# Query tiles kept in SBUF beside the running sums, instead of one load per unit

### What is the reference?

```python
w_phys = (silu(rbf @ w1 + b1) @ w2 + b2) * cutoff[:, None]
msg_phys = xn[col] * w_phys
Q, K, V = (xn @ wq + bq), (xn @ wk + bk), (xn @ wv + bv)      # each (n, NH, HD)
q_e, k_e, v_e = (Q[row], K[col], V[col])
scores = sum(q_e * k_e, axis=-1) / sqrt(HD) * cutoff[:, None]
attn = softmax(scores, axis=1)                                 # over the heads
combined = msg_phys + gate * (attn[..., None] * v_e).reshape(-1, H)
aggr = segment_sum(combined, row, num_segments=n)
return x + aggr @ wo + bo
```

### What was edited?

`aggr` gets two rows more. All query tiles are loaded into it once, tile b in row b + 2, in two transfers: eight tiles ahead of the records, the other 90 behind the first eight record loads. TensorE reads the query of a unit from there, with a second register load per turn for the buckets one unit ahead. Rows 0 and 1 are cleared at the start; ahead of each copy into row b, ScalarE clears row b + 1. The clears of the whole array by GpSimd and VectorE, the query loads per unit and SyncE's register loads are gone. Each bucket has at least one unit now.

```diff
-        aggr = sb("aggr", [P, BUCKETS, H], F32)
+        aggr = sb("aggr", [P, BUCKETS + QLAG, H], F32)
...
-            link(dve.tensor_scalar(units_i[:], kv_ps[:, 0:BUCKETS], float(UNIT - 1), None, ALU.add))
+            link(dve.tensor_scalar(units_i[:], kv_ps[:, 0:BUCKETS], 1.0, float(UNIT - 1), ALU.max, ALU.add))
...
-            bucket_of = [None] * DEPTH
+            sp.dma_start(aggr[:, QLAG:QLAG + DEPTH, :], q_v[:, 0:DEPTH, :]).then_inc(q_in[0], 16)
...
-                if not first:
-                    sp.wait_ge(s["qe_done"], u - (DEPTH - 1))
-                sp.dma_start(qt[:, k], q_v[bass.ds(bucket_of[k], 1)].rearrange("a p f -> p (a f)")).then_inc(q_in[k], 16)
+                if first and k == DEPTH - 1:
+                    sp.dma_start(aggr[:, QLAG + DEPTH:QLAG + BUCKETS, :], q_v[:, DEPTH:BUCKETS, :]).then_inc(q_in[1], 16)
...
-            pool.memset(aggr[:, 0:ZSPLIT, :], 0.0).then_inc(s["zeroed"], 1)
...
             def keep(u, k, b):
+                if isinstance(u, int) and u == 0:
+                    act.wait_ge(s["zeroed"], 1)
+                else:
+                    act.wait_ge(s["ag_added"], u)
+                act.activation(aggr[:, bass.ds(b + 1, 1), :].rearrange("p a f -> p (a f)"), zrow[:], ACT.Copy)
                 act.wait_ge(s["ag_done"], u + 1)
...
-            def query(u, k, i, first):
+            def query(u, k, b, first):
                 pe.wait_ge(s["ohT_ready"], u + 1)
-                pe.wait_ge(q_in[k], i * 16 + 16)
+                if k == 0:
+                    pe.wait_ge(q_in[0 if first else 1], 16)
...
-                    m = pe.matmul(q_ps[k % 2][:, j, :], ohT[:, k % 2, j, :], qt[:, k, :], start=(j == 0), stop=True, skip_group_check=True)
+                    m = pe.matmul(q_ps[k % 2][:, j, :], ohT[:, k % 2, j, :], aggr[:, bass.ds(b + QLAG, 1), :].rearrange("p a f -> p (a f)"), start=(j == 0), stop=True, skip_group_check=True)
...
+                    _, asker[:] = nc.values_load_multi_w_load_instructions(
+                        unit_bucket[0:1, 1:1 + DEPTH] if first else unit_bucket[0:1, bass.ds(u + 1, DEPTH)],
+                        engines=[mybir.EngineType.PE], min_val=0, max_val=BUCKETS - 1)
...
-            dve.memset(aggr[:, ZSPLIT:, :], 0.0).then_inc(s["zeroed"], 1)
+            dve.memset(zrow[:], 0.0)
+            dve.memset(aggr[:, 0:QLAG, :], 0.0).then_inc(s["zeroed"], 1)
```

More of the change, by code:

```diff
@@ L66 @@
 LAG = 3
+QLAG = 2
 NG = 7
@@ L87, in build @@
         bparts = sb("bparts", [3, 4 * H], BF16)
-        unit_bucket = sb("unit_bucket", [1, UNITS], I32)
+        unit_bucket = sb("unit_bucket", [1, UNITS + DEPTH], I32)
         lagged_bucket = sb("lagged_bucket", [1, UNITS + DEPTH], I32)
@@ L417, in _ @@
             dve.memset(lagged_bucket[:, 0:LAG], 0)
+            dve.memset(unit_bucket[:, UNITS:], 0)
             dve.memset(lagged_bucket[:, LAG + UNITS:], 0).then_inc(s["unit_ready"], 1)
@@ L767, in edges @@
         dst_i = sb("udst", [P, DEPTH, 2], I32)
-        qt = sb("uq", [P, DEPTH, H])
+        zrow = sb("uzero", [P, H])
         kvx = sb("ukvx", [P, KVDEPTH, 2, TAB])
@@ L790, in edges @@
         rec_in = [sem(f"u_rec_in{k}") for k in range(DEPTH)]
-        q_in = [sem(f"u_q_in{k}") for k in range(DEPTH)]
+        q_in = [sem(f"u_q_in{k}") for k in range(2)]
         kvx_in = [sem(f"u_kvx_in{k}") for k in range(KVDEPTH)]
@@ L794, in edges @@
         GATHER_AHEAD, SELECT_AHEAD, TURN_AHEAD = 3, 4, 2
-        ZSPLIT = 2 * BUCKETS // 5
         rec_v = recs.rearrange("(u p j) f -> u p j f", p=P, j=2)
-        q_v = queries.rearrange("(b p) f -> b p f", p=P)
+        q_v = queries.rearrange("(b p) f -> p b f", p=P)
         def turns(eng, body):
@@ L819, in _ @@
         def _(sp):
-            bucket_of = [None] * DEPTH
+            sp.dma_start(aggr[:, QLAG:QLAG + DEPTH, :], q_v[:, 0:DEPTH, :]).then_inc(q_in[0], 16)
             def unit(u, k, i, first, last):
-                if k == 0:
-                    _, bucket_of[:] = nc.values_load_multi_w_load_instructions(
-                        unit_bucket[0:1, bass.ds(u, DEPTH)], engines=[mybir.EngineType.SP], min_val=0, max_val=BUCKETS - 1)
                 if not first:
@@ L951, in aggregate @@
                 if begin and k == 0:
-                    pe.wait_ge(s["zeroed"], 2)
+                    pe.wait_ge(s["zeroed"], 1)
                 else:
@@ L959, in _ @@
             query(0, 0, 0, True)
+            asker = [None] * DEPTH
             bucket_of = [None] * DEPTH
             def unit(u, k, i, first, last):
+                if k == 0:
+                    _, asker[:] = nc.values_load_multi_w_load_instructions(
+                        unit_bucket[0:1, 1:1 + DEPTH] if first else unit_bucket[0:1, bass.ds(u + 1, DEPTH)],
+                        engines=[mybir.EngineType.PE], min_val=0, max_val=BUCKETS - 1)
                 if k == 0:
@@ L968, in unit @@
                 ahead(turn, TURN_AHEAD, u, k, i, first, last)
-                ahead(query, 1, u, k, i, first, last)
+                if not (last and k + 1 >= DEPTH):
+                    query(u + 1, (k + 1) % DEPTH, asker[k], first and k + 1 < DEPTH)
                 if not (first and k < LAG):
```

### Where does the old version spend its time?

The page is one execution under the profiler, slowest core; times in us unless marked ns, Lnnn a source line. Parts: engine busy times, 40 slices in busy tenths (PEclk is TensorE's granted clock), DMA queues, the critical chain, the costliest instruction groups (busy, mean ns, idle before and its releaser), DMA issues. The chain is left out here.

```text
span 6625.8 us, 119639 instructions
## 1 busy us (share of the span) xinstructions
PE 5836.8 (88%) x25871; PEld 4305.9 (65%) x25872; DVE 4483.4 (68%) x11027; ACT 2949.5 (45%) x10604; POOL 4899.1 (74%) x5435
## 2 busy tenths in 40 slices
PE   1479999999999999788888888888888888888889
PEld 0256666666666666567777666777667676777666
DVE  8888865555544542377777777777777777777773
ACT  5123333333333333255555555555555555555542
POOL 2267777667767766788888888888888888888870
PEclk9789999999999999899999999999999999999999
DMA  8333444443444444389889988999889898998995
GB/s 282 120 107 122 141 149 148 147 148 127 149 145 154 153 147 140 128 290 302 300 304 307 301 299 296 308 304 303 299 301 303 301 304 300 307 305 303 296 277 155
DMA packets 608545, 1535.92 MB, mean 232 GB/s; under 512 B 91748, under 2 KB 275096, under 8 KB 605218
## 3 DMA queue, kind: packets, MB, share of 16 engines
q0 software_dynamic: 230240, 977.13, 43.9%
q1 hardware_dynamic: 327264, 479.38, 21.9%
q10 hardware_dynamic: 50850, 77.03, 3.3%
HBM read 1182.96 MB, written 350.21 MB: 231 GB/s over the span
## 5 line engine op out<-in xcount | busy, mean ns | idle before, releaser
L302 POOL DMA_INDIRECT records<-rows,slot_i x1660 | 1747.8, 1053 | 867.4 <-issue 490.9
L845 POOL DMA_INDIRECT ukvx<-kvx_table,udst x1856 | 1934.1, 1042 | 553.9 <-issue 427.5
L560 PE MATMUL w_ps<-w2s,hid 128*128 128x256 f32 x6656 | 1563.0, 389 | 61.2 <-DVE rows L503 60.6
L560 PEld LDWEIGHTS w_ps<-w2s,hid 128*128 128x128 f32 x6656 | 1254.7, 194 | 387.8 <-issue 127.4
L503 DVE TENSOR_TENSOR rows<-w_ps,b2b 128x512 f32<-128x512 f32 x832 | 571.4, 687 | 1008.6 <-PE w_ps L560 1007.9
L987 DVE TENSOR_TENSOR uprod<-uq_ps,ukvx 128x512 f32<-128x512 f32 x928 | 641.1, 691 | 851.8 <-DMA ukvx<-kvx_table,udst 832.9
L854 POOL TENSOR_SCALAR uonehot<-iota,urec 128x128 f32<-128x128 f32 x1856 | 1133.5, 624 | 30.5
L666 ACT ACTIVATE hid<-hid_ps,b1t 128x512 f32<-128x512 f32 x832 | 526.0, 683 | 1231.5 <-PE hid_ps L549 1091.3
L938 PE MATMUL uq_ps<-uq,uonehotT 128*128 128x256 f32 x3712 | 968.8, 384 | 0.0
L947 PE MATMUL ag_ps<-uphys,uonehot_cut 128*128 128x256 f32 x3712 | 954.5, 380 | 1.6 <-ACT aggr L897 1.6
L950 PE MATMUL ag_ps<-uav,uonehot 128*128 128x256 f32 x3712 | 953.0, 379 | 0.0
(11 more groups left out here) (137 smaller groups left out, 6415.8 us busy)
## 6 DMA issues: line engine op xcount, KB each, us to landing
urec<-records SPq DMA_DIRECT2D x928, 260.0 KB
uq<-query_table SPq DMA_DIRECT2D x928, 128.0 KB, 5.2
rbf_in<-in_edge_attr SPq DMA_DIRECT2D x207, 256.0 KB, 2.9
kvx_table<-kvx ACTq DMA_DIRECT2D x10, 3456.0 KB, 14.4
ukvx<-kvx_table,udst POOLq DMA_INDIRECT x1856
records<-rows,slot_i POOLq DMA_INDIRECT x1661, 2.4
records<-kvx SPq DMA_DIRECT2D x1, 25480.0 KB
fbase<-x_plus_h SPq DMA_DIRECT2D x14, 896.0 KB, 7.0
```

Source lines behind the costliest of these rows:

```text
L302: pool.indirect_dma_start(recs, bass.IndirectOffsetOnAxis(ap=slot_i[:, q, t:t + 1], axis=0), rows[:, q, t, :], None).then_inc(scattered[q] ...
L560: m = pe.matmul(w_ps[j % 2][:, h, :], hid[:, k % 2, c, h, j * P:(j + 1) * P], w2s[:, c, :], start=(h == 0 and c == 0), stop=(c == 1), skip ...
L845: pool.indirect_dma_start(kvx[:, k % KVDEPTH, j, :], None, table, bass.IndirectOffsetOnAxis(ap=dst_i[:, k, j:j + 1], axis=0)).then_inc(kvx ...
```

### What were the times without the change?

| what | value |
|---|---|
| time, median of 3 runs | 6636.19 us (6631.6 to 6644.87) |
| the profiled execution | 6627.54 us, span 6625.8 us |
| busy share of the span | PE 88%, VectorE 68%, ScalarE 45%, GpSimd 74% |
| from 4000 to 5000 us | PE 884.78, VectorE 757.99, ScalarE 527.12, GpSimd 844.50 us busy; granted clock 1.00; DMA share 0.90, 302 GB/s |
| query loads, SyncE's queue | x928, 128.0 KB each, median 5.2 us to landing |
| record loads, SyncE's queue | x928, 260.0 KB each |
| table gathers, GpSimd's queue | x1856, 977.13 MB moved by that queue in the whole span, the scatters of the first stage among it |
| clear of `aggr` before the first sums | GpSimd 8.41 us from 2818.12, VectorE 12.65 us from 2802.8 |

### Faster or slower?

The edit cost 9.4% of the run time.

The changed kernel took 7253.43 us (median, 7248.86 to 7260.55), the kernel before 6629.69 us (6620.22 to 6644.87): a ratio of 1.094, 95% interval 1.0928 to 1.0952. It is 624 us slower, where a time 30 us under the 6636 us measured before had been forecast.

What follows compares the result with a forecast made beforehand. The prediction took GpSimd to pace the edge stage, at 3.93 us a unit against 3.71 unstretched. From 6636 us it took 45 us for lighter DMA load and added 15 us for the start: about 6606 us, range 6530 to 6665.

Steps and rivals of the forecast that it cites:

- The step that failed: Edge stage, TensorE: the second register load, about 1.0 us per eight units, fits into TensorE's slack.
- TensorE's slack: Edge stage: TensorE waits for the one-hot 44.2 us in a 400 us window, 0.43 us a unit.
- GpSimd did pace the kernel before: Edge stage: GpSimd's two gathers and two one-hot builds set the pace, 3.71 us a unit when nothing is stretched.
- The bulk load of the queries: Start: 12.5 MB at once, about 42 us at 300 GB/s, partly covered by units 0 to 7; about 15 us lost net.
- ScalarE's extra clear: Edge stage: about 0.4 us a unit, fits into TensorE's slack and the 71.7 us ScalarE waits for the sums.
- The lighter DMA load: Edge stage: 11% fewer KB per unit compete with the gathers; 0.05 us a unit, about 45 us gained.
- the 0.22 us: Edge stage: stretch of the average unit, 3.93 - 3.71 us, about 200 us in all; a quarter credited as gain.
- the one term: Edge stage, TensorE: the second register load, about 1.0 us per eight units, taken as absorbed and not added to the sum.
- The strongest rival: Stretching is GpSimd's own, nothing comes back; bulk load stalls the start by 30 us: 6665 us; slower at all given 0.22.

### Why was the prediction wrong?

**The main cause.** The change gives TensorE's sequencer, which passes the matmuls on to the array, a second register load per turn of eight units, and TensorE stands still for 5.1 us in each of 116 turns where it had stood for some 0.6. This load alone, added to the kernel before with its values unused, made 7247.8 us out of 6625.7; the whole change measured 7253.4 us. The change without that load took 6609.2 us.

**The step that failed** is the one by which the second load, priced at about 1.0 us per eight units, fits into TensorE's slack (the 0.43 us per unit that it waits for one-hots) and so costs nothing. Three things were wrong in it.

*The size.* The 1.0 us was the idle time ahead of the turn's first weight load in the kernel before, and that is only the end of a register load that shows. A whole load with its eight bounds checks takes 2.9 us (0.59 us and 8 x 0.29 us), and in the turns read TensorE's sequencer was some 2.5 us ahead of the array, so all but the end of it was hidden under matmuls already passed on. The two loads stand right behind each other and have that lead only once, so the added one is bare in full: with a second load of 2.9 us in the kernel before, the pause grew from 0.6 to 3.7 us. The sequencer's own lines in the trace of the kernel before show the 2.9 us of one load, and that is the duration that belonged into the sum; in the changed kernel the two loads took 7.3 us together, the slow start (next) among it.

*The start.* The added load reads eight entries from u + 1, and takes 1.95 us where each load of eight from a multiple of eight takes 0.52 to 0.59. Started at u instead, the load added to the kernel before cost 397 us instead of 622 (7023.0 us), and in the change the same correction gave 7035.8 us. This could not be read ahead of time, as no load of the kernel before began anywhere else.

The Trainium skill (DMA: Bandwidth & Descriptors, "Latency and other measured facts") has a floor of about 600 ns for what it calls tensor_load. The loads stand in these traces as TENSOR_LOAD: the 0.59 us on TensorE agree, while ScalarE's 0.55 and SyncE's 0.52 us lie a little below.

*The slack.* 0.43 us per unit is 3.4 us per turn, but it is spread over eight units, and the pause comes in one piece. The buffers between TensorE, VectorE and GpSimd don't bridge 5.1 us: the queries come late, VectorE waits for them up to 5.0 us, and GpSimd, which sets the pace, stood still up to 6.9 us for VectorE to free a gather buffer. Behind the pause that was read the granted clock was 0.50 for a unit, with TensorE working without a gap, so that a group of four matmuls took 1.92 us instead of 1.03. By the busy shares, a turn grew by 3.4 us of idle time and 1.9 us of matmuls at the lower clock. The split is counted in the trace; no run kept the pause and took the lower clock away.

The Trainium skill (TensorE: Matmul & The Clock Gate, "HAM oscillation — how this bites in real kernels") describes a kernel that pays for the lower clock anew in every step, since each step begins with a wait. The rows here agree: 0.50 behind the pause, 1.00 later in the same turn, and a mean of 0.92.

**What was right.** GpSimd did pace the kernel before: it waited for other engines for only 126 us of the 3649 us between its first and last gather. Its gathers and one-hots stayed as they were. The bulk load of the queries was charged 15 us net at the start; with the second load left out, unit 16 came 13.4 us later, and GpSimd waited 17.9 us for a record load there. ScalarE's extra clear, 0.40 us per unit, was absorbed in the same run.

**What was right by luck.** The lighter DMA load was credited with 0.05 us per unit, as gathers that are stretched less. With the second load left out, a turn took 31.07 us instead of 31.39, which is 0.04 us per unit, at a DMA share of 0.84 instead of 0.90. The size is right, but not the way: the gathers took 1056 ns in the mean, where they had taken 1042, and 49 us came back in GpSimd's waits for buffers (126 to 77 us). So most of the 0.22 us by which a unit was longer than an undisturbed one, 126 of about 200 us, had been such waits before the change. Which of the things taken away shortened them is open, as no run separates them. Without the one term the sum was 6606 us, and without the one load the kernel took 6609.2 us; that it comes so near is in part this luck.

**The strongest rival** that was written down, a stalled start with nothing given back (6665 us), didn't happen. The one that did happen, a term taken as absorbed because a mean slack exceeds a mean cost, was not among those considered.

**What helps** is to load less, not only better: one load of twelve values for both uses took 6777.4 us, with a pause of 2.1 us per turn, still 2.2% over the kernel before. Before the change SyncE had carried a load of these buckets, and no row of the waits names an engine that waited for the query loads behind it.

### What carries over to other kernels?

Price a register load by the sequencer's own lines, load and checks together (2.9 us here), and not by the idle time that it leaves on the engine (0.6 us): what is hidden is hidden by a lead that a load right behind it won't find. Count what comes in one piece per loop turn against the buffers that must bridge it, not against a mean slack per unit. A register load that moves from the engine that issues transfers to TensorE is a new cost on TensorE's instruction stream, even where fewer bytes move and the matmuls stay the same. And a time that comes out as forecast doesn't prove the way there: read whether the rows that were to shrink did.

### What did the hardware show unexpectedly?

- A register load of eight int32 entries took 0.59 us from a multiple of eight entries and 1.95 us from one entry behind it, on the same engine, at the same place and from the same array. One of twelve entries from a multiple of eight took 0.85 us. Other starts weren't measured, so what boundary counts, and why, is open.
- Behind a load, each value with its bounds check took about 0.29 us of TensorE's sequencer, so eight values cost more (2.3 us) than the load itself. No run left the checks out.
- A pause of 5.1 us was followed by a unit at a granted clock of 0.50. With pauses of 3.7 us and of 2.1 us per turn the windows' mean clock was 0.94 and 0.97, with 0.6 us it was 1.00. Behind the pauses of 2.1 us the matmuls were slowed in 58 of 114 turns, behind the longer ones in nearly all.
- At a DMA share of 0.72, 0.84 and 0.90 (the change, the change without the added load, the kernel before) the mean gather took 1043, 1056 and 1042 ns: where the DMA load was lighter, a gather did not hold GpSimd for a shorter time.
